# Two attention layers on one core: stacked mask terms, key sums folded into an eviction, finer first and last units

### What does this kernel compute?

```python
xn = layernorm(x) * g1 + b1
q, k, v = xn @ Wq + bq, xn @ Wk + bk, xn @ Wv + bv
# layer 0: k = -inf and v = 0 where masked; layer 1: k += (1 - mask) * -1e6, v *= mask
q = softmax(q over the features of a head)
k = softmax(k over the tokens)
att = einsum("bshe,bshd->bhed", k, v)      # one small matrix per head
y = einsum("bthd,bhed->bthe", q, att)
scale, shift = split(silu(cond) @ W_emb + b_emb)
h = layernorm(y) * g2 + b2
h = silu(h * (1 + scale) + shift) @ W_out + b_out
x = x + h
```

### What does the change do?

- Units: each layer now has nine. Layer 0 begins with two units of two sequences, layer 1 ends with two; the rest have four. That makes 18 units.
- Mask terms: the masks lie in one tile per layer, one sequence per partition (layer 1's in three stacked parts), and k's product picks a sequence by a column of zeros and ones that is read as a broadcast weight; four products of 128 columns stand where one of 512 did. The mask rows, their zeroing and their DMAs are gone.
- Keys of layer 1: the exponentials are transposed as they are, and the eviction of the k-v product multiplies by the reciprocal of the sums and by the head mask at once, one instruction for each sequence. Layer 0 keeps its division.
- Biases: a DMA writes them to all partitions; two small products with one row are gone, and a part of the folded weights is formed ahead.
- Norms: the mean is subtracted straight from the statistics; ScalarE forms only the variance plus epsilon. For layer 0's first two units and layer 1's last two, VectorE does this and the norm of x or y.
- The loads are ordered anew, the output weights come apart from the others, the exp table is loaded at the start, and the static order on every engine is new. The part of the layer 0 mask term that did nothing but carry a count of valid tokens moved into the FiLM columns.

The core of the diff:

```diff
-UNITS = [(l, f, G) for l in (0, 1) for f in range(0, NSEQ, G)]
+SIZES = ((2, 2) + (4,) * 7, (4,) * 7 + (2, 2))
+UNITS = [(l, sum(SIZES[l][:i]), n) for l in (0, 1) for i, n in enumerate(SIZES[l])]
 NU = len(UNITS)
 FIRST = [min(u for u in range(NU) if UNITS[u][0] == l) for l in (0, 1)]
 
-MASK_ROWS = (2, 3)
+ELSEWHERE = {"xadj": {"dve": (0, 1)}, "xnorm": {"dve": (0, 1)}, "yadj": {"dve": (16, 17)}, "z": {"dve": (16, 17)}}
...
+        def bias_rows(l):
+
+            return vectors[l, 0:4].rearrange("v d -> (v d)").unsqueeze(0).broadcast_to([128, 512])
...
-            def load_mask_rows(l, first):
-                sp.wait_ge(R["mask_parts"], l + 1)
-                sp.wait_ge(RL["mask_zero"][l], 2)
-                for r in range(MASK_ROWS[l]):
-                    sp.dma_start(mask_rows[l][r:r + 1, :], mparts[:, first + r, :]
-                                 ).then_inc(mrow_in[l], 16)
+            def load_w(l):
+                sp.dma_start(w_raw[:, l, 0:3], weights[:, l, 0:3]).then_inc(w_in[l], 16)
+
+            def load_w_out(l):
+                sp.dma_start(w_raw[:, l, 3], weights[:, l, 3]).then_inc(wout_in[l], 16)
...
             load_x(0)
-            sp.dma_start(w_raw[:, 0], weights[:, 0]).then_inc(w_in[0], 16)
+            load_w(0)
             load_x(1)
+            load_x(2)
             sp.dma_start(cond_sb[:, :], cond).then_inc(cond_in, 16)
-            load_x(2)
-            load_mask_rows(0, 0)
+            for p in range(3):
+                sp.dma_start(mask1_f[32 * p:32 * p + 32, :], mask1.rearrange("b t one -> b (t one)")
+                             ).then_inc(mask_in[1], 16)
+            load_x(3)
+            sp.dma_start(flat(bias_rep[:, 1]), bias_rows(1)).then_inc(bias_in[1], 16)
+            load_w(1)
             sp.dma_start(w_emb[:, :, :, :], emb_w).then_inc(emb_in, 16)
-            sp.dma_start(w_raw[:, 1], weights[:, 1]).then_inc(w_in[1], 16)
-            for u in range(3, FIRST[1]):
+            load_w_out(0)
+            for u in range(4, FIRST[1]):
                 load_x(u)
-            load_mask_rows(1, 2)
+            load_w_out(1)
...
+            def picks():
+                dve.wait_ge(R["ident"], 1)
+                nc.vector.tensor_reduce(pick[:, :], ident[:, :].rearrange("r (p b) -> r b p", b=NSEQ), AX.X, ALU.max
+                                        ).then_inc(R["pick"], 1)
+
             def vector_columns():
                 dve.wait_ge(R["cols_ps"], 1)
-                nc.vector.tensor_copy(vec_cols[:, :], b_xt[:, 0:2 * NV]).then_inc(R["cols"], 1)
+                step(nc.vector.tensor_copy(vec_cols[:, :], b_xt[:, 0:2 * NV]))
+                both = vec_cols[:, :].rearrange("c (l v) -> c l v", l=2)
+                step(nc.vector.tensor_tensor(shift_sub[:, :], both[:, :, V_B1], both[:, :, V_G1], ALU.subtract))
+                nc.vector.tensor_scalar(shift_col[:, :], shift_sub[:, :], 1.0 / 128, 1.0, ALU.mult, ALU.mult
+                                        ).then_inc(R["shift"], 1)
+                nc.vector.tensor_scalar(half_cols[:, :, :], both[:, :, V_G2:V_B2 + 1], 0.5, 1.0, ALU.mult, ALU.mult
+                                        ).then_inc(R["cols"], 1)
                 dve.wait_ge(R["cols"], 1)
-                dve.wait_ge(R["ones"], 1)
-
-            def shift_of(l):
-                step(nc.vector.tensor_tensor(shift_col[:, l:l + 1], vec(l, V_B1), vec(l, V_G1), ALU.subtract))
-                nc.vector.tensor_scalar(shift_rep[:, l, :], ones[:, 0:128], shift_col[:, l:l + 1], 1.0 / 128,
-                                        ALU.mult, ALU.mult).then_inc(RL["shift"][l], 1)
...
+            def base_weights(l):
+                dve.wait_ge(w_in[l], 16)
+                dve.wait_ge(RL["bias_128th"][l], 1)
+                nc.vector.scalar_tensor_tensor(out=w_base[:, l], in0=flat(w_raw[:, l, 0:3]), scalar=vec(l, V_G1),
+                                               in1=bias_128th[:, l], op0=ALU.mult, op1=ALU.add
+                                               ).then_inc(RL["w_base"][l], 1)
 
             def fold_weights(l):
                 ps = y_bank[0] if l == 0 else b_out
                 dve.wait_ge(RL["fold_ps"][l], 1)
-                nc.vector.scalar_tensor_tensor(out=flat(w_fold[:, l]), in0=flat(w_raw[:, l, 0:3]), scalar=vec(l, V_G1),
-                                               in1=ps[:, 0:384], op0=ALU.mult, op1=ALU.add
-                                               ).then_inc(RL["w_fold"][l], 1)
+                dve.wait_ge(RL["w_base"][l], 1)
+                nc.vector.tensor_tensor(flat(w_fold[:, l]), ps[:, 0:384], w_base[:, l], ALU.add
+                                        ).then_inc(RL["w_fold"][l], 1)
 
             def out_bias(l):
 
-                ps = y_bank[0] if l == 0 else b_out
-                dve.wait_ge(RL["fold_ps"][l], 1)
-                step(nc.vector.tensor_copy(ob_hi[64:128, l], ps[64:128, 384:512]))
-                nc.vector.tensor_copy(ob[0:64, l], ps[0:64, 384:512])
-                nc.vector.tensor_tensor(ob[64:128, l], ps[64:128, 384:512], ob_hi[64:128, l], ALU.subtract
+                dve.wait_ge(bias_in[l], 16)
+                step(nc.vector.tensor_copy(ob[:, l], bias_rep[:, l, 3]))
+                nc.vector.tensor_tensor(ob[64:128, l], bias_rep[64:128, l, 3], ob[64:128, l], ALU.subtract
...
             def mask_parts_0():
-                dve.wait_ge(mask_in, 32)
-                nc.vector.tensor_scalar(mparts[:, 0, :], mask0_i[:, :], 1, -3.0e38, ALU.is_equal, ALU.mult)
-                step(nc.vector.tensor_scalar(valid_raw[:, :], mask0_i[:, :], 1, 1.0, ALU.not_equal, ALU.mult))
-                step(nc.vector.tensor_reduce(n_valid[:, 0:1], valid_raw[:, :], AX.X, ALU.add))
-                step(nc.vector.reciprocal(n_valid[:, 1:2], n_valid[:, 0:1]))
-                step(nc.vector.tensor_scalar(n_valid[:, 2:3], n_valid[:, 1:2], 0.0, 1.0, ALU.mult, ALU.mult))
-
-                nc.vector.tensor_scalar(mparts[:, 1, :], valid_raw[:, :], 0.0, n_valid[:, 2:3], ALU.mult, ALU.add
-                                        ).then_inc(R["mask_parts"], 1)
+
+                dve.wait_ge(mask_in[0], 16)
+                nc.vector.tensor_scalar(mask_stack[0][0:NSEQ, :], mask0_i[:, :], 1, -3.0e38, ALU.is_equal, ALU.mult
+                                        ).then_inc(RL["mask"][0], 1)
+                nc.vector.tensor_scalar(valid_raw[:, :], mask0_i[:, :], 1, 1.0, ALU.not_equal, ALU.mult
+                                        ).then_inc(R["valid_raw"], 1)
...
+            def x_adjust_dve(u):
+                p, n = u % 2, UNITS[u][2]
+                wait(dve, "xstat", u + 1)
+                wait(dve, "xrstd", u - 1)
+                nc.vector.tensor_scalar(x_var[p][:, 0:n], x_stat[p][:, 0:n, 1], EPS, 1.0, ALU.add, ALU.mult
+                                        ).then_inc(S["xadj_dve"], 1)
+
+            def x_norm_dve(u):
+                p, n = u % 2, UNITS[u][2]
+                wait(dve, "xrstd", u + 1)
+                wait(dve, "xstat", u + 1)
+                wait(dve, "xt", u - 1)
+                for i in range(n):
+                    last = nc.vector.tensor_scalar(xn[p][:, i, :], slots(u)[:, i, :], x_stat[p][:, i, 0:1],
+                                                   x_rstd[p][:, i:i + 1], ALU.subtract, ALU.mult)
+                last.then_inc(S["xnorm_dve"], 1)
...
-                nc.vector.tensor_tensor(attn[l][u % 2][:, 0:n, 0:128], by_seq(wide(b_kv, u)),
-                                        same_head[l][:, :].unsqueeze(1).broadcast_to([128, n, 128]),
-                                        ALU.mult).then_inc(S["at"], 1)
+                if l == 0:
+                    nc.vector.tensor_tensor(attn[l][u % 2][:, 0:n, 0:128], by_seq(wide(b_kv, u)),
+                                            same_head[l][:, :].unsqueeze(1).broadcast_to([128, n, 128]),
+                                            ALU.mult).then_inc(S["at"], 1)
+                else:
+
+                    wait(dve, "krsum", u + 1)
+                    for i in range(n):
+                        last = nc.vector.scalar_tensor_tensor(
+                            out=attn[l][u % 2][:, i, 0:128], in0=b_kv[:, one(i)], scalar=k_rsum[u % 2][:, i:i + 1],
+                            in1=same_head[l][:, :], op0=ALU.mult, op1=ALU.mult)
+                    last.then_inc(S["at"], 1)
...
-                wait(dve, "ekn", u - 1)
+                wait(dve, "ekn", min(u - 1, FIRST[1]))
+                wait(dve, "at", u - 1)
...
-            def zero_masks(l, half):
+
+            act.dma_start(flat(bias_rep[:, 0]), bias_rows(0)).then_inc(bias_in[0], 16)
+            act.dma_start(mask0_i[:, :], mask0).then_inc(mask_in[0], 16)
+
+            def first_table():
+
                 act.wait_ge(R["ones"], 1)
-                part = mask_rows[l][:, half * 2048:half * 2048 + 2048]
-                nc.scalar.activation(part.rearrange("r (m c) -> r m c", c=512),
```

(169 more changed lines are left out.)

245 lines of the change are left out of this document (103 added, 142 removed).

### What does the profiler show before the change?

One profiled execution on the slowest core, in us unless ns is written; L12 is line 12 of the kernel. 1 busy time (PEld: TensorE's weight loads), 2 busy tenths in 40 slices (PEclk: granted clock), 3 DMA queues, 4 the chain that ended last, 5 costly groups with the idle time before them and its releaser, 6 DMA issues.

```text
span 143.9 us, 3845 instructions
## 1 busy us (share of the span) xinstructions
PE 129.9 (90%) x1085; PEld 104.9 (73%) x1085; DVE 123.4 (86%) x446; ACT 113.0 (78%) x384; POOL 120.8 (84%) x246
## 2 busy tenths in 40 slices
PE   6997699999999999999999799999998999795560
PEld 2335487779788877979788697887887888694450
DVE  3796699999999999999999889999995978968531
ACT  1954779989778987999789699999797989837630
POOL 7397589999999999999999999999999992994500
PEclk9999999999999999999999999999999999999999
DMA  4507910000000000000000000000000220202242
GB/s 146 167 5 247 301 41 2 2 0 0 5 7 2 5 0 0 7 0 0 2 0 5 2 0 7 0 2 0 5 0 0 75 77 0 75 5 73 75 139 79
DMA packets 9319, 5.61 MB, mean 39 GB/s; under 512 B 604, under 2 KB 8912, under 8 KB 9298
## 3 DMA queue, kind: packets, MB, share of 16 engines
q1 hardware_dynamic: 9168, 5.32, 12.4%
q10 hardware_dynamic: 130, 0.05, 0.1%
HBM read 3.23 MB, written 2.10 MB: 37 GB/s over the span
## 4 chain that ended last, share of the span: by engine, by line
POOL 46%; PE 15%; DVE 13%; issue 12%; DMA 6%; ACT 2%; SPq 2%; POOLq 0%; DVEq 0%; ACTq 0%
POOL yn L258 14%; POOL ekn_t L267 11%; POOL xn L242 8%; POOL y_rstd L250 7%; POOL x_rstd L234 6%; DMA xs<-in_x_dram 6%; PE b_out L831 3%; DVE y_sums L479 2%; DVE h_t L448 2%; DVE x_sums L393 1%; DVE y_sb L469 1%; DVE xl_t L417 1%; PE b_y L806 1%; PE b_kv L792 1%; ACT mask_rows L545 1%
## 5 line engine op out<-in xcount | busy, mean ns | idle before, releaser
L258 POOL TENSOR_SCALAR yn<-y_sb,y_adj,y_rstd 128x128 f32<-128x128 f32 x64 | 29.5, 474 | 1.4
L596 ACT ACTIVATE u_t<-b_v,film_b,film_a 128x128 f32<-128x128 f32 x64 | 24.1, 464 | 7.3 <-PE b_v L814 7.2
L242 POOL TENSOR_SCALAR xn<-xs,x_adj,x_rstd 128x128 f32<-128x128 f32 x64 | 28.6, 460 | 1.3
L267 POOL TENSOR_SCALAR ekn_t<-ek_t,k_rsum 128x128 f32<-128x128 f32 x64 | 24.0, 392 | 5.3 <-DVE k_rsum L455 5.2
L605 ACT ACTIVATE ek_t<-b_k,k_nmax 128x128 f32<-128x128 f32 x64 | 22.8, 382 | 0.9 <-DVE k_nmax L434 0.8
L234 POOL TENSOR_TENSOR x_rstd<-x_adj,neg_half 128x4 f32<-128x4 f32 x16 | 17.2, 1076 | 2.9 <-ACT x_adj L553 2.7
L806 PE MATMUL b_y<-attn,eq_t 128*128 128x144 f32 (+1 forms) x128 | 18.4, 287 | 0.0
L250 POOL TENSOR_TENSOR y_rstd<-y_adj,neg_half 128x4 f32<-128x4 f32 x16 | 16.5, 1033 | 2.1 <-ACT y_adj L553 2.1
L831 PEld LDWEIGHTS b_out<-w_raw,h_t 128*128 128x128 f32 x128 | 16.8, 192 | 0.5
L831 PE MATMUL b_out<-w_raw,h_t 128*128 128x128 f32 x128 | 16.9, 275 | 0.0
L806 PEld LDWEIGHTS b_y<-attn,eq_t 128*128 128x128 f32 x128 | 16.5, 190 | 0.4
(11 more groups left out here) (130 smaller groups left out, 360.6 us busy)
## 6 DMA issues: line engine op xcount, KB each, us to landing
xs<-in_x_dram SPq DMA_DIRECT2D x8, 256.0 KB, 5.1
out_dram<-xs SPq DMA_DIRECT2D x8, 256.0 KB, 2.3
w_raw<-in_weights_dram SPq DMA_DIRECT2D x2, 256.0 KB, 3.8
w_emb<-in_emb_w_dram SPq DMA_DIRECT2D x1, 512.0 KB, 3.9
mask_rows<-mparts SPq DMA_DIRECT2D x5, 8.0 KB, 1.8
cond_sb<-in_cond_dram SPq DMA_DIRECT2D x1, 32.0 KB, 3.7
vec_rows<-in_vectors_dram ACTq DMA_DIRECT2D x1, 10.0 KB
bias_row<-in_vectors_dram ACTq DMA_DIRECT2D x1, 4.0 KB
```

The lines of the kernel that those rows point to most:

```text
L242: last = nc.gpsimd.tensor_scalar(xn[p][:, i, :], slots(u)[:, i, :], x_adj[p][:, 0, i:i + 1], x_rstd[p][:, i:i + 1], ALU.add, ALU.mult)
L258: last = nc.gpsimd.tensor_scalar(yn[p][:, i, :], y_sb[p][:, one(i)], y_adj[p][:, 0, i:i + 1], y_rstd[p][:, i:i + 1], ALU.add, ALU.mult)
L267: last = nc.gpsimd.tensor_scalar(ekn_t[p][:, one(i)], ek_t[p][:, one(i)], k_rsum[p][:, i:i + 1], 1.0, ALU.mult, ALU.mult)
L596: last = nc.scalar.activation(u_t[u % 2][:, one(i)], b_v[:, one(i)], ACT.Identity, bias=film_b[:, col:col + 1], scale=film_a[:, col:col + 1])
```

### What were the times without the change?

| | |
|---|---|
| median of 3 runs | 146.28 us (146.16 to 147.78) |
| profiled execution: time, span | 145.65 us, 143.9 us |
| TensorE busy | 129.9 us (90%) |
| VectorE busy | 123.4 us (86%) |
| GpSimd busy | 120.8 us (84%) |
| ScalarE busy | 113.0 us (78%) |

### Did it help?

Run time went up by 19.8%.

The kernel takes 176.14 us (median of four runs, 175.01 to 176.97) against 146.86 us before (four runs, 146.16 to 147.78; the forecast starts from 146.3, the median of the first three), a ratio of 1.198 with an interval of 1.188 to 1.209: 20% slower. The profiled execution has a span of 174.4 us.

The account below looks back on a forecast made before the run. VectorE was taken to bound most of the kernel, GpSimd close behind. 3.6 us added work and 7.6 less idle make 4.0 less, plus 0.7 for an earlier first product: 146.3 becomes 141.6 us, 138.3 to 145.8 for 8 in 10.

Parts of the forecast that it names:

- half of 24.0 us of key normalisation: GpSimd, layer 1: its share of the key normalisation is removed, paying only through VectorE's idle time.
- the old 474 ns a sequence: GpSimd, last unit's chain in the tail: the norm priced at 474 ns a sequence, over two sequences instead of four.
- the case made for a slower kernel: New static order makes full VectorE wait: 3.6 plus 1 us, less 2.5, giving 148.4 us; slower had chance 0.09.
- about 127 us of work: VectorE over the span: about 127 us of work after the change, from 123.4, so 3.6 us added.
- The masked eviction of layer 1: VectorE, layer 1: four pieces instead of one of 675 ns, 0.25 us more for each of eight units, 2 us.
- The eight norms on VectorE: VectorE takes over eight norms of one sequence, adding 1.6 us.
- The setup and the two extra units: VectorE: fixed costs of two more units add 1.5 us; the setup comes out 1.5 us cheaper.
- Its idle time: VectorE over the span: idle time falls from 20.5 us to about 13, 7.6 us taken away.
- The tail: End of the kernel: last unit's norm, film, tanh and residual cover two sequences instead of four; VectorE idles 2.8 us less.
- the head: Start of the kernel: VectorE idles 2.3 us less, its wait for the loads of x held up by staging.
- The middle: Layer 1, where GpSimd and ScalarE held VectorE: idle time falls by 2.5 us.
- an earlier first product: Start of the kernel: the first product comes earlier, worth 0.7 us beyond the 4.0 us from work and idle time.

### Why was the prediction wrong?

The main cause of the measured outcome is one operation. The change rewrote GpSimd's two normalising instructions from "add the negated mean, multiply" to "subtract the mean, multiply", and on GpSimd the second form takes 796 ns for 128 columns where the first takes 446 (medians). GpSimd executes it 120 times. With add put back in those two instructions and nothing else touched, the changed kernel takes 142.2 us instead of 176.1; with the negated mean made by ScalarE again, so that the function is kept, it takes 142.19. The reverse holds as well: subtract alone, in the kernel before, takes it from 147 to 187.3 us.

**What bounds the kernel.** The prediction said VectorE, with GpSimd close behind. Before the change the two were level: from 18 to 125 us VectorE was busy 101.19 us and GpSimd 100.78, and from 70 to 90 us GpSimd was the fuller one. The chain of work that ended last, followed back by the profile, ran over GpSimd more than over any other engine. The two lines, of the kernel before (columns of the first: window, length, busy us and instructions of TensorE, its weight loads, VectorE, ScalarE, GpSimd, then TensorE's clock; PE is TensorE, DVE VectorE, POOL GpSimd, ACT ScalarE):

```profile
70.00:90.00 20.00, 18.88 (x176) 16.28 (x174) 18.66 (x66) 16.89 (x64) 19.68 (x39) 1.00 0.01 2
```

```profile
POOL 46%; PE 15%; DVE 13%; issue 12%; DMA 6%; ACT 2%; SPq 2%; POOLq 0%; DVEq 0%; ACTq 0%
```

So it took little to make GpSimd the bound: it had 120.8 us of work in a span of 143.9. In the changed kernel the 120 subtractions are busy 97.6 us, and the same 120 with the negated mean added are busy 54.8. That is 42.8 of the 42.9 us by which GpSimd's work differs between these two kernels (149.6 against 106.7). Work of 149.6 us on one engine does not fit into 141.6. The span differs by less, 33.9 us (174.4 against 140.5), because GpSimd's idle time is 9.0 us shorter (24.8 against 33.8).

**The step that failed.** The prediction counted on GpSimd only what left it (half of 24.0 us of key normalisation) and carried the norm over at the old 474 ns a sequence; the swap of the operation stood at nothing, in the sum and in the case made for a slower kernel. The swap cost 350 ns an instruction, which made 42.8 us of GpSimd's work and 34 us of the time. The case for a slower kernel, which put 1 us on new waits from the new order and gave 148.4 us, was not what happened either: the same order runs in 142.2 us.

**The sum for the rest.** Without the slow operation the prediction's 141.6 us meets 142.19, and its terms can be read against the profile of the run with the negated mean put back:

- VectorE was to have about 127 us of work; it has 127.9. The masked eviction of layer 1 in one piece a sequence was put at 2 us more; it is busy 9.0 us in 32 pieces (340 ns on average, overlapping in part) against 5.4 in 8 pieces of 675, 3.6 more. The eight norms on VectorE were put at 1.6 us; at 344 to 360 ns each they are busy 2.5. The setup and the two extra units were to cancel each other; together they are the rest, 1.6 us less.
- Its idle time was to fall from 20.5 to about 13; it falls to 12.6. The tail (from 125 us) gave more than forecast, 4.1 us for 2.8, and the head (the first 18 us) less, 1.6 for 2.3. The middle gave 2.2; the forecast had 2.5 for layer 1 alone, whose two stretches from 90 to 125 us gave 3.0.
- The forecast took off 0.7 us more for an earlier first product. The first product on x does start earlier, at 8.83 us for 10.73, but the sum has no room for such a term: work and idle time already make up the span, which fell by 3.4 us between the two profiled executions (4.5 more work, 7.9 less idle), where the forecast had 4.7 for the time. The medians of that comparison differ by 4.5 us (146.73 and 142.19). So a part of the close agreement is luck.

So the reading of VectorE's work and idle time was sound in the main, and what the prediction left out was the price of an instruction that looked like the old one.

**A lower clock was an effect.** In the changed kernel TensorE's granted clock is 0.928 over the span. Three stretches of it, around a wait of 2.32 us for GpSimd's norm of y that ends at 125.5 us (the same columns):

```profile
117.00:122.50 5.50, 5.44 (x55) 4.73 (x56) 3.84 (x16) 4.36 (x13) 5.29 (x8) 1.00 0.00 0
122.50:126.00 3.50, 1.18 (x9) 0.99 (x8) 3.19 (x13) 2.01 (x11) 3.50 (x5) 0.91 0.00 0
126.00:129.50 3.50, 3.50 (x20) 2.61 (x19) 0.83 (x5) 2.10 (x5) 3.40 (x5) 0.60 0.02 5
```

TensorE works almost without a gap at full speed, 2.4 GHz, then is busy for 1.18 of 3.50 us, and in the next stretch most of its work is granted half of that, 1.2 GHz. The timeline shows it in the distance from one 512-column product to the next, 0.21 us before the wait and 0.42 after it:

```profile
117.56 0.38 PE L850 MATMUL b_q<-xh_t,w_hi 128*128 128x512 f16 x1
117.77 0.38 PE L851 MATMUL b_q<-xh_t,w_lo 128*128 128x512 f16 x1
...
126.45 0.63 PE L850 MATMUL b_q<-xh_t,w_hi 128*128 128x512 f16 x1
126.87 0.63 PE L851 MATMUL b_q<-xh_t,w_lo 128*128 128x512 f16 x1
```

This is the gating that the Trainium skill describes, in "TensorE: Matmul & The Clock Gate", section "HAM oscillation — how this bites in real kernels": a wait (there for a DMA, here for another engine) lets the clock fall, and the work behind the wait starts slow. The trace agrees, with a clock of 0.60 behind the wait of 2.32 us. With add in place of subtract and nothing else changed, TensorE's wait for the norm of y falls from 15.4 to 0.5 us, the drops in the middle are gone, and the clock over the span is 0.988; a drop at the start stays, as the run with the negated mean shows too (0.50 from 12 to 15 us, where the kernel before had 1.00).

How much of the 34 us the slow clock added was not measured by itself. Two numbers suggest that it is the smaller part: TensorE's busy time is only 10.7 us longer than with the negated mean (139.3 against 128.6), and of the four runs of the changed kernel the one with the clock at 0.969 took 175.01 us and the one at 0.928 took 176.09.

**What stays open.** The parts of the rest (mask terms, key sums, biases, two-sequence units, order) were only timed together, by the run with the negated mean put back: 3.0% less than before (interval 2.3 to 3.6), so the division by part is not shown. What the clock drop at the start costs is open. Nor do the runs tell why a subtraction costs more on GpSimd.

### What carries over to other kernels?

When a diff rewrites an instruction on an engine near its limit, price the new form even if shape, operand count and result are the same: here one word in two instructions cost 24% of the time (176.1 over 142.2), more than all the rest of the change gave. On GpSimd give a tensor_scalar of this kind (float32, 64 or 128 columns measured) a negated operand and add it; the negation is a four-column instruction on ScalarE of about 0.2 us that cost nothing measurable here. After a large loss, compare mean durations of like instructions in the two traces before looking at order and waits: a minimum above the old median says that every instance is dearer.

### What did the runs show of the hardware?

- GpSimd's tensor_scalar in float32 over 128 partitions, with two per-partition operands: add and multiply take 393 ns for 64 columns and 446 for 128; with subtract and multiply they take 578 and 796 (medians). Between these two widths that is 0.8 ns against 3.4 ns a column.
- VectorE does subtract and multiply on 128 columns in 344 to 360 ns on average, so there the same form costs under half of GpSimd's 796. The Trainium skill, "GPSIMD Engine Reference", section "4.1 Engine selection", calls GpSimd about twice as slow as VectorE for operations with two input tensors and "roughly line-rate" for those with one. The runs come near that for add on GpSimd (446 ns) and disagree for subtract (796 ns), so for subtract the measurement decides. Add on VectorE was not measured.
- The order of the two operations on GpSimd makes no difference that can be seen: on average 818 ns with subtract second (one run), 828 with subtract first.
- TensorE's granted clock fell to half after stretches in which it had little to do: 0.60 over 3.5 us behind 3.5 us with 1.18 busy, and at the start, with the negated mean put back, 0.50 over 3 us behind 3 us with 1.41 busy. Where the kernel before was busy 2.33 of the same 3 us it stayed at 1.00.
